# Eight-core transformer block: chunked first loads, one rotated token sum per unit, late weights and h begun by ScalarE in paced segments

**Profile.** The page is one execution under the profiler, slowest core; times in us unless marked ns, Lnnn a source line. Parts: engine busy times, 40 slices in busy tenths (PEclk is TensorE's granted clock), DMA queues, the critical chain, the costliest instruction groups (busy, mean ns, idle before and its releaser), DMA issues.

```text
span 2700.6 us, 36813 instructions; the slowest of 8 cores (2683.3 to 2700.6 us)
## 1 busy us (share of the span) xinstructions
PE 2546.3 (94%) x11940; PEld 1179.3 (44%) x12176; DVE 1482.0 (55%) x2157; ACT 636.7 (24%) x848; POOL 547.8 (20%) x552
## 2 busy tenths in 40 slices
PE   5899999998999999889889999999979999999999
PEld 4544444444444444334334444444434444444444
DVE  4568777745776767676665565555434322222332
ACT  3432232332443333222222333320000000000000
POOL 4555444212210002233321000002221000000000
PEclk9999999999999999999999999999999999999999
DMA  9525343669644455654538434438797645365421
GB/s 255 125 48 100 73 79 63 124 136 213 163 102 101 110 111 119 144 129 100 143 79 153 92 84 99 102 108 228 178 280 211 215 172 179 104 239 172 165 93 67
DMA packets 143931, 368.51 MB, mean 136 GB/s; under 512 B 16896, under 2 KB 57984, under 8 KB 135040
## 3 DMA queue, kind: packets, MB, share of 16 engines
q0 software_dynamic: 31856, 153.14, 28.9%
q1 hardware_dynamic: 86544, 189.92, 22.6%
q10 hardware_dynamic: 25344, 23.08, 2.6%
HBM read 409.10 MB, written 98.57 MB: 188 GB/s over the span
## 4 chain that ended last, share of the span: by engine, by line
PE 80%; DVE 8%; DMA 5%; issue 4%; ACT 1%; POOL 1%; SPq 0%; DVEq 0%; ACTq 0%; POOLq 0%
PE ps L1440 48%; PE ps L1547 22%; PE ps L1536 7%; PE ps L1407 2%; DMA x_h<-x 2%; DMA s_scr<-xs 1%; DMA x_t<-x 1%; DVE hst L1039 1%; DVE wA L908 1%; DVE sumB L881 1%; DMA q_scr<-qst 1%; DVE bnst L796 1%; DVE m L978 0%; DMA wB<-wv 0%; DVE xT L881 0%
## 5 line engine op out<-in xcount | busy, mean ns | idle before, releaser
L1547 PE MATMUL ps<-wdB,hT 128*128 128x512 bf16 x2760 | 605.0, 379 | 2.9
L1440 PE MATMUL ps<-xT,wS 128*128 128x512 bf16 x2007 | 481.5, 380 | 18.5 <-ACT m4s L1278 15.3
L1547 PEld LDWEIGHTS ps<-wdB,hT 128*128 128x128 bf16 x2816 | 275.5, 98 | 332.2
L1440 PEld LDWEIGHTS ps<-xT,wS 128*128 128x128 bf16 x2048 | 199.9, 98 | 261.4 <-issue 23.1
L1440 PE MATMUL ps<-xT,wA 128*128 128x512 bf16 x1001 | 251.0, 393 | 43.0 <-DVE m L978 41.8
L1536 PE MATMUL ps<-woB,qT 128*128 128x512 bf16 x1003 | 225.9, 385 | 25.9 <-DVE woB L966 24.5
L1440 PE MATMUL ps<-xT,wB 128*128 128x512 bf16 x1004 | 240.0, 379 | 9.6 <-DVE wS L896 5.8
L1146 DVE TENSOR_TENSOR fst<-ps,sdB 128x512 f32<-128x512 f32 x64 | 44.3, 692 | 367.2 <-PE ps L1547 349.5
L1440 PE MATMUL ps<-sumB,wA 128*128 128x512 bf16 x1005 | 244.7, 384 | 1.0
L1440 PE MATMUL ps<-sumB,wB 128*128 128x512 bf16 x1002 | 239.9, 379 | 1.2
L1440 PE MATMUL ps<-sumB,wS 128*128 128x512 bf16 x1001 | 239.2, 379 | 1.2
(11 more groups left out here) (106 smaller groups left out, 2625.4 us busy)
## 6 DMA issues: line engine op xcount, KB each, us to landing
wdB<-wd_scr POOLq DMA_DIRECT2D x24, 1408.0 KB, 12.3
wA<-wg POOLq DMA_DIRECT2D x49, 512.0 KB, 5.5
wB<-wu POOLq DMA_DIRECT2D x49, 512.0 KB, 7.5
h_scr<-hst ACTq DMA_DIRECT2D x176, 128.0 KB, 2.9
wd_scr<-wd POOLq DMA_DIRECT2D x64, 352.0 KB, 9.5
hT<-h_scr SPq DMA_DIRECT2D x16, 1408.0 KB, 13.2
x_t<-x SPq DMA_DIRECT2D x16, 1024.0 KB, 17.6
x_h<-x SPq DMA_DIRECT2D x32, 512.0 KB, 9.5
```

The lines of the kernel that those rows point to most:

```text
L1440: ins = e.matmul(ps[bank], a[:, k, :], b[:, k, :], start=(first and k == 0), stop=(last and k == 7), skip_group_check=not (first and last))
L1547: ins = e.matmul(ps[O_BANKS[t % 8]], hT[il // 4][:, k, il % 4 * 128:(il % 4 + 1) * 128], wdB[SLOT_OF[n]][:, k, :], start=(k == 0), stop=(k ...
```

**Timings so far.**

| | before |
|---|---|
| time, median of 3 runs | 2961.87 us |
| lowest and highest | 2703.51 and 2965.99 us |
| time of the profiled execution | 2702.14 us |
| its span, slowest core | 2700.6 us |
| spans of the eight cores | 2683.3 to 2700.6 us |
| mean granted TensorE clock, core 0 | 0.983 |
| PE / DVE / ACT / POOL busy | 94% / 55% / 24% / 20% |
| DMA queues: SP's and GpSimd's | 22.6% and 28.9% of 16 engines' span |

**Task.**

```
xn  = layernorm(x)                                   # x: 8 x 2048 x 2048 f32
# attention-like part, on xn, with a second layernorm inside
Q, K, V = split(layernorm(xn)*gamma+beta @ W_in + b_in)
K, V = rotary(K), rotary(V)                          # first 1024 features
A = 0.5 * sum_tokens(K/|K| * V/|V|) + 0.5            # one number per feature
s = (A * Q) @ W_out + b_out + xn
# feed-forward part, on xn, weights int32 in 0..255 less 128, times a scale per row
h = silu(xn @ Wg.T) * (xn @ Wu.T)                    # hidden 5632
out = x + s * silu(h @ Wd.T)
```

**Patch.** Four things. The x tiles 0 and 1 are loaded in four chunks with a semaphore each, and the opening is reordered on every engine: GpSimd scales x tile 1 ahead of the second weight load and tile 3 ahead of the third, tiles 6 and 7 are measured earlier, and TensorE no longer starts projection 4 before projection 3 is whole. The three token sums of a rotated pair, of which two (and the third of the pair before) stood in one unit at `j == 4`, stand one in each of three units at `j == 3`; the plain sums move to `j == 3` too. The loads of `hT` (from SP's queue) and of `wdB` (from GpSimd's) are all issued by ScalarE, in quarters, those for the start of the down projection at output projection tiles 22, 26, 30, 34 (`hT0`) and 38, 42, 46, 50 (`wdB0`). The scaling of `woB` begins at tile 6 of a block, not 8, and the offset of `wdB0` moves from tiles 2 to 8 to tiles 6 to 12 of the last block.

```diff
 def load_x(il):
+    if il < 2:
+        for c in range(4):
+            cols = slice(c * 512, (c + 1) * 512)
+            e.dma_start(x_t[il][:, cols], x_in[il * 128:(il + 1) * 128, cols]).then_inc(d_xc[il][c], 16)
+        return
 # GpSimd, opening
     scale_x2(0)
+    scale_x2(1)
     load_w(1)
-    scale_x2(1)
     scale_x2(2)
+    scale_x2(3)
     load_w(2)
-    scale_x2(3)
 # VectorE, ScalarE (rsq for stats), opening
+    stats(6)
     plain(0)
-    stats(6)
+    stats(7)
     plain(1)
     both(2)
-    stats(7)
-    both(3)
-    plain(2)
     stats(8)
     stats(9)
+    plain(2)
+    both(3)
     plain(3)
 # TensorE, opening
     both(3, 0)
-    both(4, 0)
     both(3, 1)
-    both(4, 1)
-    for u in range(5, NPL):
+    for u in range(4, NPL):
 # VectorE, in the units
-    if j == 4:
+    if j == 3:
         k = i - A_AT
         if 0 <= k < len(A_TASKS):
             a_plain(k)
         k = i - A_ROT_AT
-        if k >= 3 and k % 3 == 0 and k <= 3 * len(A_ROT):
-            a_rot(k // 3 - 1, 1)
-        if 0 <= k < 3 * len(A_ROT) and k % 3 == 0:
-            a_rot(k // 3, 0)          # two token sums
+        if 0 <= k < 3 * len(A_ROT):
+            a_rot(k // 3, k % 3)      # one token sum
 # VectorE, output projection
-    if il >= 8 and j < 3:
-        scale_wo(j + 1, 2 * (il - 8)) ...
-    if j == 3 and il in (2, 4, 6, 8):
-        sub_wd(0, il // 2 - 1)
+    if 6 <= il < 14 and j < 3:
+        scale_wo(j + 1, 2 * (il - 6)) ...
+    if j == 3 and il in (6, 8, 10, 12):
+        sub_wd(0, il // 2 - 3)
 # SP
-    if t == 36:
-        load_hT(0, 0)                 # four loads of 1408 KB
-    if t == 60:
-        e.wait_ge(t_y, 60)
-        load_hT(1, 0)
 # GpSimd: load_wd(0, s) at tiles 40, 42, 44, 46, and all later load_wd, taken out
 # ScalarE, after the last unit
+    for s in range(4):
+        e.wait_ge(t_y, 22 + 4 * s)
+        load_hT(0, 0, s)
+    for s in range(4):
+        e.wait_ge(t_y, 38 + 4 * s)
+        load_wd(0, s)
+    e.wait_ge(t_y, 60)
+    for s in range(4):
+        load_hT(1, 0, s)
+    ...
+    for s in range(4):
+        load_wd(1, s)
     for t in range(64):
         e.wait_ge(v_fd, t + 1)
         e.activation(fst[t % 2], fst[t % 2], AF.Silu).then_inc(a_fd, 1)
+        # then load_wd(2..5) at t + 1 in (8, 16, 40, 48), load_hT(0, 1) at 27, load_hT(1, 1) at 31
```

More of the change, by code:

```diff
@@ L311, in build_program @@
     d_cst, d_id = sem("d_cst"), sem("d_id")
+    d_xc = [[sem(f"d_xc{i}_{c}") for c in range(4)] for i in range(2)]
     d_x = [sem(f"d_x{i}") for i in range(NXT)]
@@ L347, in build_program, with x_loads @@
     v_self, a_self, g_self = sem("v_self"), sem("a_self"), sem("g_self")
+    def x_loads(il):
+        return il // NXT + (0 if il % NXT < 2 else 1)
     def row(ap):
@@ L542, in prog_sync @@
             e.wait_ge(d_hs[b], 16 * NGU // 4)
[L544 to L547, removed]
         for t in range(64):
@@ L593, in prog_sync @@
                         s_f[t % 3]).then_inc(d_o[t % 3], 16)
-            if t in (27, 31):
-                e.wait_ge(t_d, t + 1)
-                load_hT((27, 31).index(t), 1)
         for i in range(3):
@@ L601, in scale_x2 @@
         def scale_x2(il):
-            e.wait_ge(d_x[il % NXT], 16 * (il // NXT + 1))
+            if il >= 2:
+                e.wait_ge(d_x[il % NXT], 16 * x_loads(il))
+            else:
+                for c in range(4):
+                    e.wait_ge(d_xc[il][c], 16)
             e.wait_ge(a_rr, il + 1)
@@ L744, in prog_gpsimd @@
                     load_wo_part(0, part)
[L746 to L749, removed]
         e.wait_ge(t_m, 7 * NU)
@@ L757, in prog_gpsimd @@
             load_wo_part(1, part)
-        e.wait_ge(d_wn, 16 * 64)
         for b in (2, 3):
@@ L766, in prog_gpsimd @@
                 load_wo_part(t // 16 + 1, il // 2 - 1)
-            if t in (40, 42, 44, 46):
-                load_wd(0, (t - 40) // 2)
             e.wait_ge(d_xy[t % 4], 16 * (t // 4 + 1))
@@ L773, in prog_gpsimd @@
                             ALU.add, ALU.mult).then_inc(g_xs, 1)
[L774 to L782, removed]
     def prog_vector(e):
@@ L943, in a_rot @@
                 token_sum(pb[0], 8 + 2 * r, p, junk).then_inc(v_ar, 1)
+            elif part == 1:
                 e.wait_ge(d_pb[1], 16 * (5 + k + 1))
@@ L1060, in extra @@
                 k = i - A_ROT_AT
-                if k >= 3 and k % 3 == 0 and k <= 3 * len(A_ROT):
-                    a_rot(k // 3 - 1, 1)
-                if 0 <= k < 3 * len(A_ROT) and k % 3 == 0:
-                    a_rot(k // 3, 0)
+                if 0 <= k < 3 * len(A_ROT):
+                    a_rot(k // 3, k % 3)
+            if j == 4:
                 if i == A_END + 1:
@@ L1133, in prog_vector @@
                 e.tensor_tensor(xs[t % 4], xs[t % 4], ps[O_BANKS[t % 8]], ALU.add).then_inc(v_s, 1)
-                if il >= 8 and j < 3:
-                    scale_wo(j + 1, 2 * (il - 8))
-                    scale_wo(j + 1, 2 * (il - 8) + 1)
-                if j == 3 and il in (2, 4, 6, 8):
-                    sub_wd(0, il // 2 - 1)
+                if 6 <= il < 14 and j < 3:
+                    scale_wo(j + 1, 2 * (il - 6))
+                    scale_wo(j + 1, 2 * (il - 6) + 1)
+                if j == 3 and il in (6, 8, 10, 12):
+                    sub_wd(0, il // 2 - 3)
         for t in range(64):
@@ L1344, in prog_scalar @@
         rsq(5)
+        rsq(6)
         plain(0)
-        rsq(6)
+        rsq(7)
         plain(1)
         both(2)
-        rsq(7)
-        both(3)
-        plain(2)
         rsq(8)
         rsq(9)
+        plain(2)
+        both(3)
         plain(3)
@@ L1371, in prog_scalar, with load_hT, load_wd @@
         store_h(NU - 1)
+        def load_hT(g, hh, s):
+            e.dma_start(hT[g][:, s * SEG:(s + 1) * SEG, :],
+                        h_scr[2 * hh + g, :, s * SEG:(s + 1) * SEG, :]).then_inc(d_hT[g], 16)
+        def load_wd(n, s):
+            j, slot = (0, 1, 2, 3, 1, 0)[n], SLOT_OF[n]
+            e.dma_start(wdB[slot][:, s * SEG:(s + 1) * SEG, :],
+                        wd_scr[j, :, s * SEG:(s + 1) * SEG, :]).then_inc(d_wd[slot][s], 16)
+        for b in range(8):
+            e.wait_ge(d_hs[b], 16 * NGU // 4)
+        e.wait_ge(d_wn, 16 * 64)
+        for s in range(4):
[7 more added lines that the diff above has]
+            load_hT(1, 0, s)
+        e.wait_ge(t_y, 64)
+        e.wait_ge(v_s, 64)
+        for b in range(4):
+            e.wait_ge(d_ss[b], 16 * 16)
+        for s in range(4):
+            load_wd(1, s)
         for t in range(64):
@@ L1374, in prog_scalar @@
             e.activation(fst[t % 2], fst[t % 2], AF.Silu).then_inc(a_fd, 1)
+            if t + 1 in (8, 16, 40, 48):
+                for s in range(4):
+                    e.wait_ge(t_d, t + 1)
+                    load_wd((8, 16, 40, 48).index(t + 1) + 2, s)
+            if t in (27, 31):
+                for s in range(4):
+                    load_hT((27, 31).index(t), 1, s)
     def prog_tensor(e):
```

**After the run.** The edit saved 2.6% of the run time.

| | before | after |
|---|---|---|
| time, median | 2832.69 us, 4 runs (2700.84 to 2965.99) | 2632.34 us, 4 runs (2626.71 to 2774.13) |
| time of the profiled execution | 2702.14 us | 2626.71 us |
| its span, slowest core | 2700.6 us (core 0) | 2625.2 us (core 5) |
| spans of the eight cores | 2683.3 to 2700.6 us | 2605.4 to 2625.2 us |
| mean granted clock of the cores | 0.982 to 0.987 | 0.993 to 0.996 |

The ratio is 0.9735, with a 95% interval from 0.9704 to 0.9765; it leaves out executions in which one die ran at a lower clock, and those are why the medians lie further apart than the profiled executions. The change is 2.65%, or 72 us of 2702.

The account below looks back on a forecast made before the run. TensorE, busy 94% of 2700.6 us, was taken as the bound; 30 us (rotated sums) + 25 (output projection) + 7 (opening) = 62 us off the profiled 2702 us gave 2640 us, range 2612 to 2688.

Parts of the forecast that it names:

- the opening: Start of the kernel: shorter first 19.2 us and nearly no wait for the fourth weight tile; 7 us gain forecast.
- The rotated term: Units with rotated token sums: one sum per unit removes most of TensorE's 42 us idle in 300; 30 us gain.
- The first 19.2 us can shrink by 1 to 3 us by chunks: Opening: chunked loads and earlier scaling shorten the first 19.2 us by 1 to 3 us.
- The wait of about 7 us for the fourth weight tile: Opening: this 7.2 us wait should nearly go, since projection 3, which frees its slot, ends two half projections sooner.
- The output projection: Reads of h moved and spaced, woB scaled earlier: nearly all of TensorE's 24.5 us wait goes; 25 us gain.
- The rival: DMA collisions, VectorE stalls on woB and j == 3 delays give back all 62 us and 15 more, 2717 us; slower 0.05.

**Why the prediction came near in total and was wrong in its terms.**

The forecast was 62 us less, from the profiled 2702 us to 2640 us. The profiled execution after took 2626.71 us and the ratio is 0.9735, so 72 us less. It was reckoned from the profiled execution. Set against the median before, 2961.87 us, the same 2640 us claims 322 us, over four times what was measured; so the number on record was tied to the wrong basis, and should have been given as a change of 2.3% as well. Two of its three terms missed, and in opposite directions: 25 us too little for the rotated sums, 9 too much for the opening. That the total came within 10 us is in part luck.

**Main cause.** 55 of the 78.5 us that the four stages give on the median core come from the 24 units with the rotated sums, which went from 348.1 to 293.1 us. With this part alone put into the kernel before, the time fell to 0.9787 and these units took 290.2 us, the full rate. Two things had met in one unit of three: three token sums of 1.2 us each, and VectorE operations stretched by GpSimd's rotation (1.23 us to 2.95, 0.74 to 3.15). With the sums left bunched and the rotation cut to 32 columns, the same units took 292 us; with the rotation whole and the sums spread at `j == 3`, 290.2 us (`j` numbers the places between a unit's products). So bunched sums are nearly harmless without the rotation, and the rotation is harmless with the sums at `j == 3`. Spread but left at `j == 4` the units took 308.6 us, 18 more: there the sum stands right in front of the last combinations and the stretched operations. At `j == 3` it fills time in which VectorE was idle. The operation behind that place, in such a unit before (first, core 0) and after (second, core 5):

```profile
1232.05 0.69 DVE L1007 TENSOR_TENSOR part<-m,ps 128x512 f32<-128x512 f32 x1 [3.53 <-ACT sig L1322]
1232.26 0.69 DVE L995 TENSOR_TENSOR part<-m,ps 128x512 f32<-128x512 f32 x1 [2.04 <-ACT sig L1309]
```

The idle time before it shrank from 3.53 to 2.04 us, and it still starts when ScalarE's sig is ready. Bunched sums at `j == 3` were not tried.

**The rotated term was mis-sized: 30 us forecast, 55 measured.** The prediction named the place and what waits there, but priced it by TensorE's idle time, 42 us in 300, and took 12 us off for GpSimd's stretching. Both steps failed. The granted clock was 0.94 in that stretch and 1.00 after, which idle time doesn't count; the right price was the length of the units against the full rate, 348.1 - 289.8 = 58 us, to be had from the trace before. And the stretching that was left cost TensorE nothing: with the sums alone changed the units reached the full rate. There was also less of it. The prediction had the rotation stay as long as it was, but in that run GpSimd's first two operations took 2.12 and 2.47 us in the median, not 3.16 and 3.09, and VectorE was busy 207 us in these units, not 239. The clock follows the waits here: in the stretch where it was 0.94 TensorE had idle gaps of up to 6.5 us, and where they are gone it is 1.00. In one such unit (core 0) TensorE was idle 1.38 and then 2.23 us, and the granted clock of the 3 us from the end of these waits reads 0.60, so of its two levels, 1.2 and 2.4 GHz, it was mostly at the lower; eight matmuls took 3.24 us there, and 1.89 us at 1.00. The Trainium skill, "TensorE: Matmul & The Clock Gate", section "What's actually happening", says that the default state is throttled and activity releases the throttle; the rise from 0.94 to 1.00 agrees.

**The opening had the wrong sign: 7 us forecast as gain, 2.1 us measured as loss.** "The first 19.2 us can shrink by 1 to 3 us by chunks" was the step that failed. Eight chunks take SP 5.03 us to issue, and the fourth chunk of tile 0 came at 16.6 us, after weights that GpSimd had issued in between, where the whole tile had come at 6.9 us (both on core 5); the first transposes started some 8 us later (26.3 to 27.9 us for 18.1 to 19.8). With the two tiles loaded whole and all else changed, unit 0 started at 176.0 us, against 183.3 with chunks and 181.2 before. So the reordering gained 5 us and the chunks lost 7. The wait of about 7 us for the fourth weight tile did go, as forecast, but one of 7.0 us for xT came in its stead: by the timelines, the half projection that stood there before had filled the time until x tiles 6 and 7 were ready. No run changed this order alone.

**The output projection had the right size, 25 us forecast and 24.2 measured, with a wrong mechanism.** The prediction put the late tiles down to four reads of h ahead of the stores in SP's queue. With those reads alone on ScalarE's queue, at the same tile, the stage stayed at 246.1 to 252.4 us (248.3 to 252.5 before) and a store still took 23.46 us to land. So it is not the queue they stand in. That it is the bytes in flight fits this, but is argued. The Trainium skill, "DMA: Bandwidth & Descriptors", section "Issuing engines are not separate DMA queues", says that DMAs run on the same 16 engines and interleave, whichever engine began them; that run agrees. With pacing, the moved queue and the earlier scaling of woB together, in the kernel before, the stage shrank to 229.7 us. Which of pacing and the two tiles' earlier scaling does more was not tried. The stores are still late: on the slowest core one took 20.54 us after, shown by its chain of waits, and TensorE waited 7.5 us:

```profile
1919.18 20.54 DMA s_scr<-xs
...
1952.60 0.62 DVE woB L954 x2
```

Two of the other cores had no such wait and took 221.0 and 221.1 us, which is the full rate (2816 matmuls of the down projection take 607.6 us, so 1024 take 220.9).

**The rival fell.** It had ScalarE's loads collide with the DMA traffic of the output projection and the sums at `j == 3` delay every unit, so that all was given back. The DMA share in the output projection did rise, from 0.80 to 0.87, and the stage still got 24 us shorter; and with the sums at `j == 3` the units ran at full rate.

**What to carry to other kernels.**

Price a stall by the length of the repeated unit against its length at full rate elsewhere in the same trace, not by idle time: that includes what the stall takes from the clock. Spread an in-order engine's side work over the slots where it waits for a product anyway, and look in the timeline for operations of one form with two durations, since they show what another engine does to it. Before splitting a first load to start earlier, count the issue time of the pieces and what another queue issues meanwhile: the last piece counts, not the first.

**What the runs showed of the hardware that was not expected.**

A VectorE operation with both inputs in SBUF (0.68 us) took 3.01 us when it met GpSimd's 2.14 us operation, and ended 0.5 us after it; an operation beside it that read PSUM kept its 0.74 us.

Either engine can be the one that is held up. In the kernel before, a token sum that began 0.04 us before GpSimd's first operation kept its 1.23 us, and GpSimd's operation took 3.17 us, not 2.14; the next sum, begun while it ran, took 2.95 us. The 3.01 us operation above had begun 0.32 us before GpSimd's, and there it was VectorE that was held up. What decides is open. So the sum of 1.23 us that was read as running alone did not run alone.

A granted clock between the two levels appeared: with the sums alone changed, it was 0.81 between 110 and 195 us on core 0, with TensorE busy 49.56 us of the first 50, and sixteen matmuls took 4.37 us there where they took 3.62 at 1.00. Unit 0 then came at 191 to 195 us on all cores of that run. No opening with 0.81 in it was compared with one without. The Trainium skill, "TensorE: Matmul & The Clock Gate", section "Seeing it yourself", names a peak-current limit that takes a whole die to 13/16 of its clock; 0.81 in the row agrees with the size, but these runs do not show a whole die. With the sums spread at `j == 4`, cores 0 and 1 had 1.00 from 110 to 180 us and cores 2 and 3 of the same die 0.81; with the reads of h on ScalarE's queue, cores 0 and 1 had 0.81 from 2600 to 2690 us and the other six 1.00.
